# Two groups of the last layer through all eight experts in place, and the sorted parts regrouped to nine and five

### Which function is being tuned?

```python
def _L1_ffn_ref(x, W_router, b_router, W1, b1, W2, b2):
    NUM_EXPERTS, TOP_K = 8, 2                      # N_EMBD = 128, D_FF = 512
    flat_x = x.reshape(-1, D)
    logits = flat_x @ W_router + b_router
    top_vals, top_idx = jax.lax.top_k(logits, TOP_K)
    neg_inf = jnp.full_like(logits, -jnp.inf)
    sparse_logits = neg_inf.at[jnp.arange(T)[:, None], top_idx].set(top_vals)
    router_weights = jax.nn.softmax(sparse_logits, axis=-1)
    final_output = jnp.zeros_like(flat_x)
    for e in range(NUM_EXPERTS):
        expert_mask = jnp.any(top_idx == e, axis=-1)
        h = jax.nn.relu(flat_x @ W1[e] + b1[e])
        y = h @ W2[e] + b2[e]
        w = router_weights[:, e] * expert_mask.astype(x.dtype)
        final_output = final_output + y * w[:, None]
    return final_output.reshape(Bv, Sv, D)

...
x = x + _L1_attn_ref(_layernorm(x, axis=-1), L1_attn_W1, ...)
x = x + _L1_ffn_ref(_layernorm(x, axis=-1), L1_ffn_W_router, ...)
return x
```

### What was edited?

The last two groups of layer 1 (14 and 15) become two "dense" parts of one group each: they are not sorted, scattered, loaded back, stored or gathered. Each goes through all eight experts, one tile for each, straight from the transposed normalized tokens that the attention left on the chip. The result of each tile is multiplied by a gate for its expert (zero where a token didn't choose it) and added to the residual by one more VectorE operation. The sorted parts of layer 1 have nine and five groups, 25 and 17 tiles, so that layer 1 has 25 + 17 + 8 + 8 = 58 tiles and 14 x 2 = 28 scatters and as many gathers. The scheduler's durations and its tuned weights are other numbers too, so the order of the whole program differs.

```diff
-PARTS = ((0, 0, 8), (0, 8, 16), (1, 0, 8), (1, 8, 16))
+PARTS = ((0, 0, 8, False), (0, 8, 16, False), (1, 0, 9, False), (1, 9, 14, False), (1, 14, 15, True), (1, 15, 16, True))
 NP = len(PARTS)
-PART_OF = {(l, g): p for p, (l, a, b) in enumerate(PARTS) for g in range(a, b)}
-PART_JOBS = [[NUMBER[l, g] for g in range(a, b)] for l, a, b in PARTS]
-ENDS = [n for p in sorted(range(NP), key=lambda p: max(PART_JOBS[p])) for n in PART_JOBS[p]]
+PART_OF = {(l, g): p for p, (l, a, b, dense) in enumerate(PARTS) for g in range(a, b)}
+PART_JOBS = [[NUMBER[l, g] for g in range(a, b)] for l, a, b, dense in PARTS]
+DENSE = [dense for l, a, b, dense in PARTS]
+NS = DENSE.index(True) if any(DENSE) else NP
+ENDS = [n for p in sorted(range(NS), key=lambda p: max(PART_JOBS[p])) for n in PART_JOBS[p]]
...
-    return 2 * (PARTS[p][2] - PARTS[p][1]) + E_N - 1
+    return E_N if DENSE[p] else 2 * (PARTS[p][2] - PARTS[p][1]) + E_N - 1
...
     def experts(p):
         l, jobs = PARTS[p][0], PART_JOBS[p]
-        add("sort", p, 0, *[("route", n, 0, DVE) for n in jobs])
-        for n in jobs:
-            for m in range(2):
-                add("scat", n, m, ("sort", p, 0, DVE))
+        if not DENSE[p]:
+            add("sort", p, 0, *[("route", n, 0, DVE) for n in jobs])
+            for n in jobs:
+                for m in range(2):
+                    add("scat", n, m, ("sort", p, 0, DVE))
+        else:
+            add("gates", jobs[0], 0, ("route", jobs[0], 0, VACT))
         for t in range(tiles_in(p)):
             q = TILE0[p] + t
 
...
                 r, m = tile(back)
                 return [("tup", r, m, step_parts("tup", r, m)[-1][0])]
 
+            slot = old("tdown", NH, PE)
+            if DENSE[p]:
+                add("wload", p, t, *old("tdown", NW, DVE))
+                add("tup", p, t, ("lnT", jobs[0], 2, VACT), ("wload", p, t, SP), act=slot, dve=slot)
+                add("tdown", p, t, ("tup", p, t, step_parts("tup", p, t)[-1][0]),
+                    dve=[("gates", jobs[0], 0, DVE)] + [y for y in old("ystore", NY, SP) if not DENSE[y[1]]])
+                continue
             add("wload", p, t, ("sort", p, 0, DVE), *old("tdown", NW, DVE))
             add("xload", p, t, ("scat", jobs[-1], 1, POOL), *old("tT", NX, VACT))
             add("tT", p, t, ("xload", p, t, SP), act=old("tup", NXT, PE))
-            slot = old("tdown", NH, PE)
             add("tup", p, t, ("tT", p, t, VACT), ("wload", p, t, SP), act=old_h(NTH) if l == 0 else slot,
                 dve=slot)
             add("tdown", p, t, ("tup", p, t, step_parts("tup", p, t)[-1][0]), dve=old("ystore", NY, SP))
             add("ystore", p, t, ("tdown", p, t, DVE))
+        if DENSE[p]:
+            add("xstore", jobs[0], 0, ("tdown", p, E_N - 1, DVE))
+            return
         for n in jobs:
             for m in range(2):
                 add("gath", n, m, ("ystore", p, tiles_in(p) - 1, SP), *([("mix", ENDS[END_AT[n] - NR], 0, DVE)] if END_AT[n] >= NR else []))
...
-STICK = 0.8243
-EAGER, REACH, LAG = 0.05836, 0.0026, 30.19
...
+STICK = 0.4361
+EAGER, REACH, LAG = 0.00219, 0.0067, 137.42
...
                     l = PARTS[n][0]
+                    wait(sp, y_done, q + 1 - NW)
+                    if DENSE[n]:
+                        sp.dma_start(blob[k][:, 0:BLOB[l]], blob_d[l][m]).then_inc(blob_in[k], 16)
+                        continue
                     sp.wait_ge(sort_step, SORT_N * n + SORT_N)
-                    wait(sp, y_done, q + 1 - NW)
...
                 elif kind == "xstore":
-                    sp.wait_ge(mix_step, 3 * END_AT[n] + 3)
+                    if is_dense(n):
+                        sp.wait_ge(whole_step, E_N * dense_at(n) + E_N)
+                    else:
+                        sp.wait_ge(mix_step, 3 * END_AT[n] + 3)
...
-                    pe.wait_ge(xgT_done, q + 1)
+                    if DENSE[n]:
+                        j = PART_JOBS[n][0]
+                        tokens = xnT[j % STREAMS][:, :]
+                        pe.wait_ge(xnT_done[j % STREAMS], at(j // STREAMS, 3, 3))
+                    else:
+                        tokens = xgT[:, q % NXT, :]
+                        pe.wait_ge(xgT_done, q + 1)
                     for k in range(4):
                         ins = nc.tensor.matmul(ps[:, k * 128:k * 128 + 128], blob[q % NW][:, k * 128:k * 128 + 128],
-                                               xgT[:, q % NXT, :], start=True, stop=True)
+                                               tokens, start=True, stop=True)
...
+                    if DENSE[p]:
+                        continue
                     dve.wait_ge(route_step, base + 4)
                     nc.vector.tensor_tensor(either[p][:, h, :], chosen[p][:, h, 0, :], chosen[p][:, h, 1, :],
                                             ALU.add).then_inc(route_step, 1)
                     if h == 0:
-                        dve.wait_ge(jscaled_done, 3 + NP)
+                        dve.wait_ge(jscaled_done, 3 + NS)
                     dve.wait_ge(route_step, base + 5)
                     nc.vector.tensor_tensor(counted[p][:, h + 1, :], counted[p][:, h, :], either[p][:, h, :],
                                             ALU.add).then_inc(route_step, 1)
+                elif kind == "gates":
+
+                    p, k = PART_OF[l, g], 3 * dense_at(n)
+                    two = chosen[p][:, 0, :, :]
+                    mine = gates[:, p - NS, :]
+                    dve.wait_ge(gate_done, n + 1)
+                    nc.vector.scalar_tensor_tensor(share[:, n, :], c(f"pair{l}"), tanh_gap[:, n:n + 1], c(f"mid{l}"), ALU.mult,
+                                                   ALU.add).then_inc(gates_step, 1)
+                    dve.wait_ge(gates_step, k + 1)
+                    dve.wait_ge(route_step, route_at(n + 1))
+                    nc.vector.tensor_scalar(mine, two[:, 0, :], share[:, n, 0:1], None, ALU.mult).then_inc(gates_step, 1)
+                    dve.wait_ge(gates_step, k + 2)
+                    nc.vector.scalar_tensor_tensor(mine, two[:, 1, :], share[:, n, 1:2], mine, ALU.mult,
+                                                   ALU.add).then_inc(gates_step, 1)
...
-                    wait(dve, y_out[q % NY], 16 * (q // NY))
+                    wait(dve, y_out[q % NY], 16 * len(range(q % NY, min(q, TILE0[NS]), NY)))
                     if PARTS[n][0]:
                         nc.vector.tensor_tensor(yt[:, q % NY, :], ps[:, 0:128], blob[q % NW][:, 1028:1156],
                                                 ALU.add).then_inc(y_done, 1)
+                        if DENSE[n]:
+                            j = PART_JOBS[n][0]
+                            mine, k = xall[:, JOBS[j][1], :], E_N * dense_at(j) + m
+                            dve.wait_ge(y_done, q + 1)
+                            dve.wait_ge(gates_step, 3 * dense_at(j) + 3)
+                            wait(dve, whole_step, k)
+                            nc.vector.scalar_tensor_tensor(mine, yt[:, q % NY, :], gates[:, n - NS, m:m + 1], mine, ALU.mult,
+                                                           ALU.add).then_inc(whole_step, 1)
```

More of the change, by code:

```diff
@@ L50 @@
 FIRST_LAYER = [sum(JOBS[k][0] == 0 for k in range(n % STREAMS, n, STREAMS)) for n in range(NJ)]
-PARTS = ((0, 0, 8), (0, 8, 16), (1, 0, 8), (1, 8, 16))
+PARTS = ((0, 0, 8, False), (0, 8, 16, False), (1, 0, 9, False), (1, 9, 14, False), (1, 14, 15, True), (1, 15, 16, True))
 NP = len(PARTS)
-PART_OF = {(l, g): p for p, (l, a, b) in enumerate(PARTS) for g in range(a, b)}
-PART_JOBS = [[NUMBER[l, g] for g in range(a, b)] for l, a, b in PARTS]
-ENDS = [n for p in sorted(range(NP), key=lambda p: max(PART_JOBS[p])) for n in PART_JOBS[p]]
+PART_OF = {(l, g): p for p, (l, a, b, dense) in enumerate(PARTS) for g in range(a, b)}
[3 more added lines that the diff above has]
+ENDS = [n for p in sorted(range(NS), key=lambda p: max(PART_JOBS[p])) for n in PART_JOBS[p]]
 END_AT = {n: k for k, n in enumerate(ENDS)}
 def tiles_in(p):
-    return 2 * (PARTS[p][2] - PARTS[p][1]) + E_N - 1
+    return E_N if DENSE[p] else 2 * (PARTS[p][2] - PARTS[p][1]) + E_N - 1
 TILE0 = [sum(tiles_in(k) for k in range(p)) for p in range(NP + 1)]
 NT = TILE0[NP]
-GMAX = max(b - a for _, a, b in PARTS)
+GMAX = max(b - a for _, a, b, _ in PARTS)
 TMAX = max(tiles_in(p) for p in range(NP))
@@ L94 @@
 NE = 5
-AFTER = (0.19, 0.14, 0.16, 0.14, 2.0)
-SCATTERED = 2.2
+AFTER = (0.19, 0.14, 0.16, 0.14, 2.3)
+SCATTERED = 2.9
 TO_PE = 0.07
@@ L106, in layer_of, with is_dense @@
     return PARTS[n][0] if kind in OF_PARTS else JOBS[n][0]
+def is_dense(n):
+    return DENSE[PART_OF[JOBS[n]]]
 def relu_on(n, m):
@@ L122, in step_parts @@
         "ptrans": ((PE, 4 * TR + .03), (VACT, .47)), "pv": ((PE, .935),),
-        "tailV": ((POOL, 1.02), (PE, 4 * TR + .02), (VACT, 1.04), (DVE, .61)),
+        "tailV": ((POOL, .58), (PE, 4 * TR + .02), (VACT, 1.04), (DVE, .61)),
```

(84 more changed lines are left out.)

### What does the profiler show before the change?

How to read it: one execution, slowest core, us unless ns; L and a number is a source line. 1 busy time by engine, 2 the same in 40 slices (tenths; PEclk the granted TensorE clock), 3 DMA queues, 4 the chain that set the end, 5 groups by cost and what they waited for, 6 DMA issues and landing times.

```text
span 1020.6 us, 28142 instructions
## 1 busy us (share of the span) xinstructions
PE 849.3 (83%) x9652; PEld 677.3 (66%) x9652; DVE 668.9 (66%) x2197; ACT 699.3 (69%) x2279; POOL 634.9 (62%) x847
## 2 busy tenths in 40 slices
PE   6997888888888999788879999899879999818760
PEld 4685666666666887666757886677657878807650
DVE  3765767767765886776766877887766776614222
ACT  4995887878786668687777568899878897302220
POOL 5497778787898656887585336755775435363005
PEclk9997999999899999998979999999999999958895
DMA  9711111111423661201032752200401332756662
GB/s 250 214 43 43 43 45 42 43 43 43 128 63 103 183 169 48 60 21 34 14 129 61 204 163 71 61 23 23 159 22 48 93 105 80 236 166 182 206 187 62
DMA packets 69001, 99.87 MB, mean 98 GB/s; under 512 B 8704, under 2 KB 50560, under 8 KB 68736
## 3 DMA queue, kind: packets, MB, share of 16 engines
q1 hardware_dynamic: 64768, 89.68, 29.8%
q0 software_dynamic: 4096, 8.40, 2.8%
HBM read 83.76 MB, written 14.29 MB: 96 GB/s over the span
## 4 chain that ended last, share of the span: by engine, by line
PE 36%; ACT 19%; DVE 14%; POOL 13%; issue 11%; DMA 6%; SPq 1%; POOLq 0%; DVEq 0%; ACTq 0%
PE bank L1206 7%; PE bank L1214 5%; ACT P L1249 5%; ACT PT L1260 4%; PE bank L1087 4%; POOL rows L1004 4%; PE bank L1162 3%; PE bank L1080 3%; ACT P L1281 3%; PE bank L1100 3%; ACT P L1252 2%; POOL yb L1014 2%; PE bank L1054 2%; DMA yb<-made,row 2%; PE bank L1179 2%
## 5 line engine op out<-in xcount | busy, mean ns | idle before, releaser
L1260 ACT COPY PT<-bank 128x512 f32<-128x512 f32 x256 | 155.2, 609 | 21.0 <-PE bank L1087 19.7
L1087 PE MATMUL bank<-cst,P 128*128 128x128 f32 x1024 | 157.3, 282 | 10.1 <-ACT P L1249 5.3
L1249 ACT ACTIVATE P<-P,nmax 128x257 f32<-128x257 f32 x256 | 135.1, 532 | 18.8 <-DVE nmax L1385 18.6
L1087 PEld LDWEIGHTS bank<-cst,P 128*128 128x128 f32 x1024 | 116.2, 144 | 44.3 <-issue 24.6
L1252 ACT ACTIVATE P<-bank,nmax 128x257 f32<-128x257 f32 x256 | 126.0, 502 | 18.3 <-DVE nmax L1389 18.1
L1385 DVE CUSTOM_DVE_ANT_0 P<-bank,maskb,mscale 128x257 f32<-128x257 f32 x256 | 110.6, 476 | 14.4 <-PE bank L1080 14.2
L1014 POOL DMA_INDIRECT yb<-made,row x64 | 62.0, 968 | 89.2 <-issue 77.6
L1080 PE MATMUL bank<-KT,spread 32*128 32x257 f32 x1024 | 93.1, 436 | 24.5 <-issue 6.6
L1206 PE MATMUL bank<-xgT,blob 128*128 128x128 f32 x736 | 102.5, 287 | 8.9 <-issue 8.1
L1389 DVE TENSOR_REDUCE nmax<-bank 128x1 f32<-128x257 f32 x256 | 95.4, 413 | 20.8 <-PE bank L1080 20.8
L1206 PEld LDWEIGHTS bank<-xgT,blob 128*128 128x128 f32 x736 | 92.9, 200 | 13.7 <-issue 11.9
(11 more groups left out here) (147 smaller groups left out, 2156.0 us busy)
## 6 DMA issues: line engine op xcount, KB each, us to landing
blob<-blob_in SPq DMA_DIRECT2D x46, 578.0 KB, 4.3
blob<-blob_in SPq DMA_DIRECT2D x46, 384.0 KB, 4.0
ctxT<-ctx_in SPq DMA_DIRECT2D x32, 514.0 KB, 3.7
maskb<-mask_in SPq DMA_DIRECT2D x64, 128.5 KB, 2.8
xg<-rows SPq DMA_DIRECT2D x92, 64.0 KB, 2.5
made<-yt SPq DMA_DIRECT2D x92, 64.0 KB, 3.0
rows<-xg SPq DMA_DIRECT2D x2, 1472.0 KB, 13.0
wsq<-wsq_in SPq DMA_DIRECT2D x1, 1032.0 KB, 6.1
```

What stands on the lines that cost most here:

```text
L1087: ins = nc.tensor.transpose(ps[:, k * 128:k * 128 + 128], P[s][:, 2 * m + k // 2, (k % 2) * 128:(k % 2) * 128 + 128], ident)
L1249: nc.scalar.activation(P[s][:, m, :], P[s][:, m, :], ACT.Exp, bias=nmax[s][:, m:m + 1], scale=-1.0, accum_out=sums[s][:, m:m + 1]).then_in ...
L1260: nc.scalar.copy(PT[:, where, m % 2 * 512:m % 2 * 512 + 512], ps[:, :]).then_inc(pt_done[s], 1)
```

### What were the times without the change?

| | before |
|---|---|
| median of three runs | 1027.56 us |
| profiled execution, its own time | 1022.35 us |
| span of the profile | 1020.6 us |
| TensorE matmul (PE) busy | 849.3 us, 83% |
| VectorE (DVE) / ScalarE (ACT) / GpSimd (POOL) busy | 668.9 / 699.3 / 634.9 us |
| made of the expert tiles | 92 loads of weights, 64 scatters, 64 gathers |

### What was expected?

TensorE bounds the kernel to about 885 us, then the last part's serial steps; from 880 us, 41 tiles x 2.5 = 102 us reach 982, plus about 3 and some 9 us give 994 us, 8 in 10 between 978 and 1013.

### Faster or slower?

The kernel now needs 4.4% less time.

The changed kernel takes 980.39 us (median of four runs, 979.85 to 981.53) against 1026.3 us before (four runs): a ratio of 0.9555, 95% interval 0.9514 to 0.9596, faster by 46 us. The profiled execution took 981.53 us.

What follows compares the result with a forecast made beforehand.

Steps and rivals of the forecast that it cites:

- What bounds the end: Whole kernel: TensorE sets the time up to about 885 us, the last part's serial steps set it behind that.
- The dense tiles fill the gap: End of layer 1: 16 dense tiles need no scatters or gathers, so can fill the 39 us without tiles, 895.9 to 934.9.
- The dense tiles run while the five-group part is gathered: Kernel's end: dense tiles run beside those gathers, so it ends with a tile's output, gated sum and store, not a gather.
- The sum: From 880 us: 41 tiles at 2.5 us end at 982 us; 3 us sum and store, some 9 us overlap and waits: 994.
- The rate: Layer 1 tiles: 2.5 us each, from 23 tiles alone in 57 us (934.9 to 992.1), used for dense tiles too.
- The count: Tiles left from 880 us: 29 in the kernel before plus 12 added, 41.
- the premise that the attention ahead stays as it was: Before 880 us: attention ahead of the remaining tiles fills TensorE as before, so 29 + 12 = 41 tiles are left.
- The 9 us on top: After 880 us: some 9 us for the overlap with the last attention and small waits that remain.
- The 3 us for the last sum and the store: Kernel's end, behind the last tile at 982 us: about 3 us for sum and store.
- The way to the other side: In-order lists put dense tiles behind waiting sorted ones: 39 us gap stays, 30 us tiles added, about 26 us gathers saved: 1032.

Runs made afterwards that it cites:

- new parts in the old order, nine-group part raised: New parts in the order of the kernel before, with the nine-group part's order weight raised from -9510.78 to 4000 so its tiles precede the last jobs' attention: 1010.85 us.

### Why was the prediction right, and which of its steps was not?

The main cause: after 885 us TensorE stood idle 70.2 us in the kernel before and stands idle 16.0 us now. The two largest pieces are gone: one wait of 20.9 us for the rows of the last sorted part, and the 28.6 us behind the last matmul, mostly gathers and mixing, of which 2.7 us are left. It takes the parts and the order together. The new parts in the old order took 1015.24 us (10 us gained), the old parts in the new order 1017.25 us (7 us gained), both together 980.39 us (46 us gained). Where the parts and the order were crossed, no weights or only those of layer 1's parts were chosen anew, so these two times are of orders that were not tuned to their parts.

| kernel | median us | last scatter starts | gathers of layer 1 start | last sorted tile stored | span | TensorE's work behind 885 us | idle behind 885 us |
|---|---|---|---|---|---|---|---|
| before | 1026.3 | 911.8 | 908.0 | 992.4 | 1020.6 | 65.4 | 70.2 |
| old parts in the new order | 1017.25 | 911.1 | 904.4 | 986.2 | 1014.5 | 58.6 | 70.9 |
| new parts in the old order | 1015.24 | 883.2 | 922.3 | 966.7 | 1014.8 | 93.1 | 36.7 |
| new parts in the old order, nine-group part raised | 1010.85 | 894.1 | 908.9 | 960.4 | 1007.1 | 87.7 | 34.4 |
| second sort behind the last route | 1004.18 | 903.6 | 907.0 | 961.8 | 1002.7 | 78.1 | 39.6 |
| last jobs' attention ahead of the tiles | 998.74 | 877.0 | 898.1 | 953.7 | 998.9 | 80.7 | 33.2 |
| changed | 980.39 | 871.1 | 885.9 | 933.5 | 978.6 | 77.6 | 16.0 |

The new parts alone take 33.5 us of idle time away, but leave 27.7 us more work behind 885 us; in the new order they leave 20.7 us less idle time and 15.5 us less work than that. In the five kernels with dense tiles the span ends 41 to 48 us behind the last sorted tile, the time of the 16 dense tiles. What differs is when that tile is done, and it is early only where the second sort is early and the nine-group part's tiles too.

**What bounds the end: right.** The forecast said that TensorE sets the time up to about 885 us and the serial steps of the last part behind it. To 885 us the two kernels' TensorE worked 783.9 and 790.2 us; the whole gain lies behind.

**The dense tiles fill the gap: wrong.** The forecast took the 39 us in which the chain shows no tile for the gap, and closed it with dense tiles. TensorE's own gap was shorter, the 20.9 us from 895.8 to 916.8 us, and dense tiles do not run there: their first matmul starts at 934.1 us, behind the last sorted tile, and their tokens came only at 933.3. Earlier tokens would not have been enough: with the last jobs' attention put ahead they were there at 905.3 us, and the dense tiles still began at 951.1 us, behind the sorted ones, as the tiles go by part. The hole closed because the last sorted part ends two groups earlier. Its scatters go out from 859.6 to 871.1 us, and the attention of the last two jobs, with the tiles left, is the work beside them. The new parts close the hole in either order (TensorE works 32.4 and 30.5 of the 35 us from 885 to 920), the old ones in neither (10.9 and 11.8). With the sort of the new part held back to the last route the kernel took 1004.18 us, 24 us more, and TensorE worked 18.4 of these 35 us (the order weights of layer 1's parts were chosen anew there, so the 24 us are not the sort's alone).

**The dense tiles run while the five-group part is gathered: right.** They start as its last tile is stored. With the gathers put behind them the kernel took 991.0 us, 10.6 us more; the end of the kernel before had shown 26 us for sixteen gathers and their mixing. The cover is not free: VectorE meets the mixes in its list and waits for the rows, two of which stand in the chain of waits with 6.70 and 5.02 us of transfer, and the dense tiles wait for VectorE (5.1 us in all).

**The sum: near the mark by luck, as two of its terms were wrong.** It had 41 tiles left after 880 us, at the 2.5 us that a tile took alone, and 9 us for small waits: 994 us. The rate was misread. The forecast gave the last part's 23 tiles the 57 us from 934.9 us on, where the chain shows them. TensorE had begun them at 916.8 us, and six were through it by 934.9:

```profile
L1540 DVE TENSOR_TENSOR yt<-bank,blob x23: 281/291/293, 922.5 to 992.1; 128x128 f32<-128x128 f32 x23
```

So the 23 tiles took 75 us, 3.3 us each. The count was wrong too. Measured are 33 tiles (264 matmul instructions at 8 a tile):

```profile
L1255 PE MATMUL bank<-blob,hT 128*128 128x128 f32 x264 | 36.4, 289 | 6.4 <-DVE hT L1588 5.1 <-ACT hT L1367 1.1
```

The kernel before had done 46 - 29 = 17 tiles of layer 1 by 880 us, the changed one 58 - 33 = 25. The attention of the last jobs was put off in exchange, to 935.5 us, so that it and the tiles fill TensorE together: 32.4 of 35 us from 885 to 920, where tiles alone had left it busy 13.03 of 20 us (960 to 980 us of the kernel before). So the premise that the attention ahead stays as it was failed. The 33 tiles and that attention took 96 us, 2.9 us for each tile: eight tiles too many stood against a rate that was too low, and the last tile ended at 976.0 us where 982 was forecast. The 9 us on top were not needed. The 3 us for the last sum and the store were 978.6 - 976.0 = 2.6 us. The predicted gain was 34 us, the measured one 46.

Where the count held, the forecast would have missed: the new parts in the old order did have 41 tiles left at 880 us, with the last jobs' attention beside them to 912.7 us. The last tile ended at 1012.4 us, 3.2 us for each, and the kernel took 1015.24 us, 21 us above the forecast and past the end of its range at 1013. That the changed kernel fell inside the range rests on its new order, for which the sum had no term.

**The way to the other side: half of it was there.** The forecast's strongest case against itself was that the dense tiles stand behind sorted ones that still wait for their rows: 1032 us. They do stand behind the sorted ones in the in-order lists. It did no harm because the sorted ones no longer wait for the last route. But how much the order matters was not in the forecast: lowering one weight, so that the last jobs' attention goes ahead of the nine-group part's tiles, cost 18 us (998.74 us).

**A smaller last part alone is not the cause in the old order.** All sorted, in parts of eleven and five groups, the kernel took 1032.34 us, 0.8% more than before. In the new order this was not tried, and since the new parts and the new order gain little without each other, that rival is not closed there.

What stays open: how the gain divides between the earlier sort, the covered gathers and the order. Their prices, taken one at a time from the changed kernel (24, 11 and 18 us), overlap. Which of the durations in the scheduler's table matter was not tried.

### What carries over to other kernels?

Where the end of a kernel is a serial step (sort, scatter, load back), ask which independent work can stand beside it, and then read in the trace whether the fixed order puts it there: here the filler was the attention of two jobs that the order held back, not the new work. A change that alters both the structure and its tuned order should be tried in the other two cells as well, since each alone gave under 1% here and both together 4.5%. And take the rate of a stage only for work that runs as that stage did, and from the engine's own rows: a chain that shows no tile for 39 us does not say that none was running.

### What did the runs show of the hardware?

A gather of 64 KB landed later where weights were being loaded beside it. The times from issue to landing, first with the old parts in the new order, where half of the gathers run at the end with at most 72 GB/s moving, then with the new parts in the old order, where 196 to 249 GB/s move from 920 to 1000 us:

```profile
DMA to landing us min/median/max: 2.4/2.6/3.8
```

```profile
DMA to landing us min/median/max: 2.5/4.3/5.8
```

In the first of the two traces the last sixteen gathers, with 63 GB/s and no load of weights beside them, took 2.4 to 2.8 us, and five between 926 and 940 us, beside weights at over 220 GB/s, 2.5 to 3.8 us. What in the load delays them was not tried. GpSimd's own row for such a gather is the same in both (median 946 and 945 ns). The Trainium skill, Perfetto Trace Analysis, section "DMA Instruction — SWDGE (GPSIMD)", says that the profile ends such an instruction when the descriptors are written and not when the data has moved. The traces agree: the row is 0.95 us and the rows come 2.4 to 5.8 us after the issue. The scheduler's table gave 2.2 us to this way in the old order and gives 2.9 in the new one (`SCATTERED`). With the new parts in the old order, where the median is 4.3 us, VectorE waited 31.2 us in all for gathered rows behind 880 us.

In the kernel before TensorE did not work from 895.8 to 916.8 us, and the granted clock from 900 to 920 us was 0.50, the 1.2 GHz level; in the same stretch of the changed kernel, with TensorE busy 17.64 of 20 us, it was 1.00, the 2.4 GHz level. The Trainium skill, TensorE: Matmul & The Clock Gate, Part 1, says that the clock falls to half when the engine has been idle; the traces agree.
